# Attention and experts kernel: first stage and attention in one block, slot loads behind second sums, router with x as the moving operand, additions that pass over rows of no token

### What does this kernel compute?

```python
def _L0_attn_ref(x, Wq, bq, Wk, bk, Wv, bv, Wo, bo):      # H = 16 heads of 32
    q, k, v = (proj(Wq, bq), proj(Wk, bk), proj(Wv, bv))
    scores = jnp.einsum('bhqd,bhkd->bhqk', q, k) / jnp.sqrt(jnp.float32(HD))
    scores = scores + _alibi_slopes(H)[None, :, None, None] * distances[None, None, None, :]
    scores = jnp.where(causal, scores, jnp.finfo(scores.dtype).min)
    ctx = jnp.einsum('bhqk,bhkd->bhqd', _softmax(scores), v)
    return ctx.transpose(0, 2, 1, 3).reshape(b, s, d) @ Wo + bo
def _L0_ffn_ref(flat, router_w, norm_w, gate_w, up_w, down_w):   # E = 8, TOP_K = 2, F_E = 256
    router_in = norm_w * (flat * rsqrt(mean(flat * flat) + EPS))
    topw, topi = top_k(softmax(router_in @ router_w.T), TOP_K)
    cw = zeros((T, E)).at[arange(T)[:, None], topi].add(topw / sum(topw))
    a = silu(einsum('td,edf->tef', flat, gate_w)) * einsum('td,edf->tef', flat, up_w)
    return einsum('ted,te->td', einsum('tef,efd->ted', a, down_w), cw) * SCALE
x = L0_attn_x                                              # 2 x 2048 x 512, float32
xn = _layernorm(x, axis=-1)
x = x + _L0_attn_ref(xn, ...) + _L0_ffn_ref(xn, ...)
```

### Which lines change?

- The router's weights, padded with zeros to 128 columns, are held and x moves: 8 matmuls of 512 columns a chunk. VectorE copies the result (`take_rows`) and four transposes turn it back (`turn_logits`).
- The first chunk of x is loaded in four pieces with a semaphore each, and its four transposed parts go to four banks.
- First stage and attention are in one block, without a barrier between them. Head 0's slot is loaded in chunk 5, head 1's in chunk 7, one transfer per projection tile; the maxima of head 0 are spread over tiles from chunk 6's first on, and they are folded, turned and stored before the last value tiles end.
- In attention the loads of the head after next are issued behind the second sums (`kind == "O" and u == 1`), not at the start of a head; the gate and up weights come in 32 pairs of loads, one pair a head, not 8.
- The indirect additions have a bounds check, so rows from T on aren't written, and an empty tile no longer waits for the addition before (`is_gt` for `max`).

```diff
-                project(nc, sb, ps, sem, locals())
+                block = early.enter_context(nc.Block())
+                used = project(nc, sb, ps, sem, locals())
...
-    beside = ((0,) * 2 * G + (3, 3, 3, 2), (0, 3, 3, 3, 2) + (3,) * 6 + (0,))
+    beside = ((0,) * G + (1,) * G + (3,) * TPC, (1, 3, 3, 3, 2, 3, 3, 3, 3, 0, 0, 0))
+    FIRST_ALONE = sum(beside[0][:2 * G])
...
-        rw = sb(ctx, "rw", [P, KD, 2 * E], F32R)
+        rw = sb(ctx, "rw", [P, KD, P], F32R)
...
-            return (mp, xt[:, 0], xt[:, 1])[m % FIRST_BANKS]
+            assert FIRST_ALONE == 4
+            return mp if m < FIRST_ALONE else (xt[:, 0], xt[:, 1], mp)[(m - FIRST_ALONE) % FIRST_BANKS]
...
-        block = ctx.enter_context(nc.Block())
+        block = t["block"]
+        def turned_x(k, first=False):
+            return (xt[:, 0], xt[:, 1], mp[:, :], pr[:, :])[k] if first else xt[:, k % 2]
...
-            sp.dma_start(xs[0][:, :, :], x_rows(0)).then_inc(x_loaded[0], 16)
+            for j in range(TPC):
+                sp.dma_start(xs[0][:, j], x[j * P:(j + 1) * P, :]).then_inc(x_first[j], 16)
...
-                *rows, bias = slot_loads(t, n, r)
-                for dst, src in rows:
-                    sp.dma_start(dst, src).then_inc(st_loaded[r], 16)
                 sp.wait_ge(al_stored, 32)
                 sp.wait_ge(k_ones, r + 1)
-                sp.dma_start(*bias).then_inc(st_loaded[r], 16)
-            def chunk(c, par, load, last=False):
+                for dst, src in slot_loads(t, n, r):
+                    sp.dma_start(dst, src).then_inc(st_loaded[r], 16)
+                    yield
+            def chunk(c, par, load, last=False, slot=()):
 
                 sp.wait_ge(xn_ready, TPC * (c + 1))
                 sp.dma_start(t["xn_d"][bass.ds(c * CH, CH), :].rearrange("(j p) d -> p j d", p=P),
...
                         sp.wait_ge(xn_stored[par], 16 * (c // 2 + 1))
                         sp.dma_start(xs[par][:, :, :], x_rows(c + 2)).then_inc(x_loaded[par], 16)
 
-                    if last and g == 0:
-                        load_slot(1, 1)
+                    if slot and g:
+                        next(slot, None)
+                if last:
+                    for p in range(2):
+                        sp.wait_ge(v_stored[p], 16 + 16 * NCH // B // 2)
+                    sp.dma_start(*values_load(t, 0, 0)).then_inc(t["v_loaded"][0], 16)
+                    sp.wait_ge(q_ones, 1)
+                    sp.wait_ge(m_rows_ready, 1)
+                    for dst, src in maxima_places(t, 0):
+                        sp.dma_start(dst, src).then_inc(m_placed, 16)
                 step = TPC // 2 if last else TPC
                 for j in range(0, TPC, step):
                     sp.wait_ge(v_low_ready, TPC + TPC * c + j + step)
                     store_values(c, par, j, step)
 
-            with nc.sync.Fori(0, NCH // 2 - 1) as i:
-                chunk(2 * i, 0, True)
-                chunk(2 * i + 1, 1, True)
-            sp.wait_ge(al_ready, 1)
-            for part in range(2):
-                sp.dma_start(t["bias_d"][part].rearrange("h (a n) -> (h a) n", n=CH), al[:, part].bitcast(F32)).then_inc(al_stored, 16)
-            load_slot(0, 0)
-            chunk(NCH - 2, 0, False)
-            chunk(NCH - 1, 1, False, last=True)
-            sp.wait_ge(q_ones, 1)
-            sp.wait_ge(m_rows_ready, 1)
-            for dst, src in maxima_places(t, 0):
-                sp.dma_start(dst, src).then_inc(m_placed, 16)
+            for c in range(NCH):
+                slot = load_slot(0, 0) if c == NCH - 3 else load_slot(1, 1) if c == NCH - 1 else ()
+                chunk(c, c % 2, c < NCH - 2, last=c == NCH - 1, slot=slot)
...
-            for w in range(3):
-                w_low(w)
+            w_low(0)
+            w_low(1)
+            pool.wait_ge(xn_ready, 2 * TPC)
+            w_low(2)
             pool.wait_ge(al_loaded, 16)
             nc.gpsimd.tensor_copy(al[:, 0], al_raw[:, :]).then_inc(al_hi_ready, 1)
             pool.wait_ge(al_hi_ready, 1)
             nc.gpsimd.tensor_tensor(al[:, 1], al_raw[:, :], al[:, 0].bitcast(F32), ALU.subtract).then_inc(al_ready, 1)
+            pool.wait_ge(al_ready, 1)
+            for part in range(2):
+                nc.gpsimd.dma_start(t["bias_d"][part].rearrange("h (a n) -> (h a) n", n=CH), al[:, part].bitcast(F32)
+                                    ).then_inc(al_stored, 16)
...
+            def take_rows(c):
+                dve.wait_ge(al_ready, 1)
+                dve.wait_ge(rows_scored, c + 1)
+                nc.vector.tensor_copy(logit_rows[:, :], pr[:, :]).then_inc(rows_taken, 1)
...
-                nc.vector.tensor_copy(halves[:, :, :], pr[:, 0:TPC * 2 * E].rearrange("p (j e) -> p j e", j=TPC)).then_inc(r_used, 1)
+                nc.vector.tensor_copy(halves[:, :, :], pr[:, :].rearrange("p (j n) -> p j n", j=TPC)[:, :, 0:2 * E]).then_inc(r_used, 1)
...
+            nc.vector.memset(rw[:, :, 2 * E:].bitcast(F32), 0.0)
...
+            def fold_maxima():
                 dve.wait_ge(m_taken, NM)
                 nc.vector.tensor_reduce(m_max[:, :], m_part[:, :, :].rearrange("p a q -> p q a"), AX.X, ALU.max
                                         ).then_inc(m_taken, 1)
+            def maxima_rows():
...
+                        take_rows(c)
+                    if last and g == G + 3:
...
                         route(c, par)
+                if not last:
+                    take_rows(c)
                 for j in range(TPC):
                     beside(2 * G + j)
+                    if last and j == 1:
+                        fold_maxima()
+                    if last and j == TPC - 1:
+                        maxima_rows()
                     keep_values(c, j)
                 if not last:
                     route(c, par)
...
-                if m >= FIRST_BANKS:
-                    pe.wait_ge(m_taken, m - FIRST_BANKS + 1)
+                if FIRST_ALONE <= m < FIRST_ALONE + 2:
+                    pe.wait_ge(xl_ready, 2 + KD * NCH)
                 elif m:
-                    pe.wait_ge(xl_ready, 2 + KD * NCH)
+                    pe.wait_ge(m_taken, m if m < FIRST_ALONE else m - FIRST_BANKS + 1)
                 nc.tensor.matmul(first_bank(m)[:, 0:w], q_st[0][0:ROW_MAX, qt * P:(qt + 1) * P],
                                  k_st[0][0:ROW_MAX, k0:k0 + w], start=True, stop=True).then_inc(m_scored, 1)
 
...
                 tile(c, 2 * G + j, lambda k: ((x_hi[par][:, k, rows], w_hi[2][:, k]), (x_lo[par][:, k, rows], w_hi[2][:, k]),
                                                  (x_hi[par][:, k, rows], w_lo[:, 2, k])), maxima)
 
-            def router_tiles(c, par):
+            def router_rows(c, par):
+                pe.wait_ge(rw_ready, 1)
                 pe.wait_ge(r_used, c + 1)
+                for k in range(KD):
+                    for n, part in enumerate((x_hi, x_lo)):
+                        last = nc.tensor.matmul(pr[:, :], rw[:, k], part[par][:, k], start=(k == 0 and n == 0),
+                                                stop=(k == KD - 1 and n == 1))
+                last.then_inc(rows_scored, 1)
+            def turn_logits(c):
+                pe.wait_ge(rows_taken, c + 1)
                 for j in range(TPC):
-                    rows = slice(j * P, (j + 1) * P)
-                    for k in range(KD):
-                        for n, part in enumerate((x_hi, x_lo)):
-                            last = nc.tensor.matmul(pr[:, 2 * E * j:2 * E * (j + 1)], part[par][:, k, rows], rw[:, k],
-                                                    start=(k == 0 and n == 0), stop=(k == KD - 1 and n == 1))
+                    last = nc.tensor.transpose(pr[:, j * P:(j + 1) * P], logit_rows[:, j * P:(j + 1) * P], ident)
                 last.then_inc(r_ready, 1)
 
             pe.wait_ge(consts_loaded, 16)
             for k in range(KD):
-                transpose_x(0, 0, k)
+                transpose_x(0, 0, k, first=True)
 
             def chunk(c, par, ahead, last=False, first_maxima=((),) * NJ):
                 pe.wait_ge(xl_ready, 2 + KD * (c + 1))
...
                     if ahead and g >= G:
                         transpose_x(c + 1, 1 - par, g - G)
                     if last and g == G:
-                        router_tiles(c, par)
+                        router_rows(c, par)
+                    if last and g == G + 2:
+                        turn_logits(c)
                     qk_tile(c, par, g, first_maxima[g])
-                pe.wait_ge(rw_ready, 1)
+                if not last:
+                    router_rows(c, par)
                 for j in range(TPC):
+                    if last and j == 2:
+                        pe.wait_ge(m_taken, M_SLOTS)
+                        nc.tensor.transpose(mp[0:QT, 0:P], m_max[:, :], ident).then_inc(m_scored, 1)
                     v_tile(c, par, j, first_maxima[2 * G + j])
-                if not last:
-                    router_tiles(c, par)
```

(92 more changed lines are left out.)

### What does the profiler show before the change?

How to read it: one execution, slowest core, us unless ns; L and a number is a source line. 1 busy time by engine, 2 the same in 40 slices (tenths; PEclk the granted TensorE clock), 3 DMA queues, 4 the chain that set the end, 5 groups by cost and what they waited for, 6 DMA issues and landing times. The chain is left out here.

```text
span 2050.0 us, 39396 instructions
## 1 busy us (share of the span) xinstructions
PE 1928.7 (94%) x8812; PEld 1447.4 (71%) x8813; DVE 1528.5 (75%) x3463; ACT 1402.3 (68%) x2746; POOL 1376.0 (67%) x1199
## 2 busy tenths in 40 slices
PE   5999999899999999999999999999978989999996
PEld 4888878666676766667666676766745767788874
DVE  6445445788898888888888888888986866666663
ACT  3323321689899898999989999898964325555553
POOL 4121112688888888888888888888967725666664
PEclk9999998899999999999999999999988999999998
DMA  6657766533242422423324242332214775666654
GB/s 220 217 194 267 258 218 195 143 94 86 71 104 54 103 73 75 101 74 89 86 64 113 54 121 54 75 81 54 56 42 150 222 257 89 108 111 106 109 103 71
DMA packets 118489, 243.96 MB, mean 119 GB/s; under 512 B 15920, under 2 KB 52656, under 8 KB 112144
## 3 DMA queue, kind: packets, MB, share of 16 engines
q1 hardware_dynamic: 100464, 206.09, 34.6%
q0 software_dynamic: 17984, 37.38, 10.5%
HBM read 139.28 MB, written 104.21 MB: 119 GB/s over the span
## 5 line engine op out<-in xcount | busy, mean ns | idle before, releaser
L1061 POOL TENSOR_TENSOR probs_lo<-probs,probs_hi 128x512 fp32r<-128x512 f32 x800 | 1010.6, 1292 | 172.2 <-ACT probs L1092 171.8
L1091 ACT ACTIVATE probs_hi<-s_ps 128x512 fp32r<-128x512 f32 x928 | 597.8, 644 | 94.6 <-DVE s_ps L1155 89.0
L1092 ACT ACTIVATE probs<-s_ps 128x512 f32<-128x512 f32 x960 | 595.6, 651 | 0.2 <-DVE s_ps L1155 0.2
L1134 DVE TENSOR_REDUCE m_part<-m_ps 128x1 f32<-128x512 f32 x744 | 490.8, 684 | 11.1 <-PE m_ps L1369 5.6
L1385 PE MATMUL s_ps<-q_st,k_st 100*128 100x512 f32 (+3 forms) x880 | 324.8, 410 | 30.5 <-ACT probs L1092 16.6
L1369 PE MATMUL m_ps<-k_st,q_st 98*128 98x512 f32 (+2 forms) x840 | 281.9, 377 | 0.0
L1403 PE MATMUL o_ps<-probs_hi,v_split 128*96 128x512 f32 (+3 forms) x748 | 280.0, 384 | 1.0 <-POOL probs_lo L1061 0.5
L1404 PE MATMUL o_ps<-probs_lo,v_split 128*96 128x512 f32 (+3 forms) x748 | 270.8, 365 | 0.0
L1131 DVE CUSTOM_DVE_ANT_0 m_ps<-m_ps,mask_row 128x128 f32<-128x128 f32 x496 | 241.7, 497 | 19.2 <-PE m_ps L1369 12.8
L1385 PEld LDWEIGHTS s_ps<-q_st,k_st 100*128 100x128 f32 x880 | 159.8, 191 | 123.9 <-ACT probs L1092 54.4
L545 POOL TENSOR_TENSOR v_rows<-v_raw,v_rows 128x512 fp32r<-128x512 f32 x32 | 41.1, 1285 | 268.4 <-ACT v_rows L601 268.4
(11 more groups left out here) (211 smaller groups left out, 3829.2 us busy)
## 6 DMA issues: line engine op xcount, KB each, us to landing
v_d<-v_rows SPq DMA_DIRECT2D x7, 3072.0 KB, 9.3
v_split<-v_d SPq DMA_DIRECT2D x22, 768.0 KB, 8.2
k_st<-k_hi_d SPq DMA_DIRECT2D x44, 256.0 KB
q_st<-q_hi_d SPq DMA_DIRECT2D x44, 256.0 KB
xs<-in_x SPq DMA_DIRECT2D x8, 1024.0 KB, 6.8
xn_d<-xs SPq DMA_DIRECT2D x8, 1024.0 KB, 11.4
q_hi_d<-qk_hi SPq DMA_DIRECT2D x32, 256.0 KB, 7.3
q_lo_d<-qk_lo SPq DMA_DIRECT2D x32, 256.0 KB, 7.6
```

Of the source, the lines that this page charges most:

```text
L1061: nc.gpsimd.tensor_tensor(*low_operands(u), ALU.subtract).then_inc(lo_ready_pool, 1)
L1091: nc.scalar.activation(probs_hi[:, P_SLOT[u]], scores, ACT.Exp, scale=SCALE)
L1092: nc.scalar.activation(scores if KIND[u] == "Q" else probs[:, P_SLOT[u]], scores, ACT.Exp, scale=SCALE).then_inc(p_ready, 1)
L1134: V.tensor_reduce(top, scores, AX.X, ALU.max).then_inc(m_taken, 1)
```

### How fast was the old version?

| | |
|---|---|
| median of 3 runs | 2050.75 us (2048.54 to 2052.06) |
| profiled execution, its own time | 2051.87 us |
| its span in the profile | 2050.0 us |
| PE busy | 1928.7 us (94%) |
| DVE busy | 1528.5 us (75%) |
| ACT busy | 1402.3 us (68%) |
| POOL busy | 1376.0 us (67%) |
| granted clock, mean | 0.976 |
| additions to the output, L1776 x71 | 122.3 us busy, 81.5 us idle before |

### What was expected?

TensorE was taken as nearly always busy up to about 345 us, through attention and experts, so time off its stream or waits shortens the kernel. 12 + 1.5 + 10 + 10 = 33.5 us takes 2050.75 to 2017; predicted 2018, range 2006 to 2030.

### Did it help?

Change in run time: -2.9%.

The kernel after takes 1991.57 us (median, 1986.56 to 1993.35) against 2051.22 us of the kernel before on the same chip: a ratio of 0.9707, interval 0.9687 to 0.9728, so 60 us less. Forecast were 2018 us, 2006 to 2030. Repeated later beside the experiments the ratio was 0.9727 (0.9707 to 0.9747): 1989.28 against 2047.20 us. The profiled execution has a span of 1991.6 us.

A forecast was written before the change was run, and what follows sets the result against it.

The forecast's parts named there:

- Attention, "I expect nothing": Attention heads: slot loads start later in a head but serve the head after next; no gain, nor from spread expert weights.
- Start, "takes half back": Before the first projection: split x and four banks save perhaps 3 us; TensorE's second wait, for later loads, leaves 1.5 us.
- Router, 12 us, 1.5 a chunk: First stage: 8 wide matmuls and four transposes replace 32 narrow matmuls of 3.86 us, saving 12 us over 8 chunks.
- Boundary, 10 us: Between first stage and attention: the 8.0 us wait for row maxima goes, with about 2 for short waits around it.
- Tail, 10 us: Kernel's end: without order among empty tiles or their writes, last addition starts near 2032 us, 9 us earlier; counted 10.
- The way to the other side: Router and attention: wide products or later loads lower the clock or stall 32 heads, 48 us, ending near 2065; slower 0.03.

### Why was the prediction wrong?

The direction was right and the size was not: 33.5 us were counted and 60 came. The main cause of the difference lies in two places that the forecast priced at nothing and at 1.5 us. In both, TensorE was held up at second hand. In attention, a burst of loads stood in the queue ahead of small stores that ScalarE waits for; at the start, GpSimd's work ran beside VectorE's and stretched it. Undone one at a time in the new kernel, these cost 11 and 10 us (each uncertain by 7) of the 56 us that the change gave on that chip. The last two chunks of the first stage gave another 8.7 us that were not counted; there the cause is shown only in part.

- **Attention, "I expect nothing".** This step failed. It asked only whether the loads come in time for the head after next, which they do, and not what stands behind them in the queue. Before, the 2.3 MB of a head's slot (six loads of 256 KB and 768 KB of values) were issued ahead of the stores of the previous head's last sums; ScalarE may not take new sums until those have landed, and it stood 21.7 us in 26 waits. With the loads behind the second sums those waits are zero and attention is 11.0 us shorter in the first pair of traces; with the loads alone put back at the start of a head the waits were 19.3 us and the kernel took 2000.9 us, 11 us over the kernel after by the ratios. The Trainium skill, "DMA: Bandwidth & Descriptors", section "Queues, rings and completion order", says that a DMA engine consumes the descriptors of one queue in ring order. The waits here agree: a store issued at 714.71 us released ScalarE at 722.04, just after the values, issued at 713.57 with 8.0 us to landing, had landed. Two delays stand in such a wait, the 3.9 us that SyncE takes to issue the loads (710.23 to 714.19) and the time that they take to move; no run tells them apart.
- **Start, "takes half back", 1.5 us.** The term was mis-sized by far: the second wait of TensorE for normalised x fell from 9.8 to 1.6 us, and the end of chunk 0 came 14.5 us earlier (2.4 us of that before the first projection, and some 1.5 of it the router's). The step that failed was the reason given for the 9.8 us, later loads. What stretched them was GpSimd: its third weight split and its memsets ran beside VectorE's normalisation, and four scalings took 4.81 us in place of 1.91. The change moves the split, and the memsets that follow it, behind that normalisation. With the wait that does this taken away, and nothing else, the scalings took 9.33 us, TensorE waited 12.9 us, and the kernel took 2001.8 us, 10 us more by the ratios. The Trainium skill, "SBUF — State Buffer", section "Who interferes with whom", says that GpSimd and VectorE share a port pair, held for a whole instruction, and that tensor_scalar can take it in its two-port mode. The trace agrees, since a tensor_scalar of 4 columns took 2.98 us and ended with GpSimd's split.
- **Router, 12 us, 1.5 a chunk.** The block became shorter as said (3.86 us before, 2.2 after). Chunks 1 to 5 became 6.6 us shorter together, 1.3 each, but that this lies near 1.5 is luck. In the kernel before, the two of these chunks that kept the clock at 1.00 took 38.7 us, and the three whose clock fell behind the narrow matmuls took 40.0, 40.0 and 40.6; in the kernel after all five take 37.9 to 38.6, 38.3 in the mean. So 4.6 of the 6.6 us lie in the falls of the clock, which the forecast didn't price, and only 0.4 us a chunk in the shorter block. Most of the rest of its 1.5 us goes into gaps, as TensorE now waits for VectorE's low part of x (3.7 us in four waits). With the old router put back into the new kernel the falls were back in four chunks and attention started 8 to 9 us later in its trace, but the kernel took 1992.7 us, only 1 us more by the ratio and 3 by the medians, uncertain by 7. Why it rose so little is not settled.
- **Last two chunks of the first stage, of which only the router was priced.** They took 97.5 us before and 85.8 after, 11.7 less, where some 3 had been counted. TensorE stood idle 5.4 us of them before and 2.4 after. Of the 5.4, 4.5 us were behind ScalarE's 8.9 us wait for a store of q, issued behind head 0's slot loads. The other 8.7 us are busy time. The clock fell to 0.50 from 317 to 323 us and to 0.54 from 337.4 to 344, each time behind the router's narrow matmuls and not behind ScalarE's wait; an estimate from these rows puts that at 6 us. How much the loads' places gave is open. With them in bursts in the new kernel it took 2003.5 us, 12.5 us more by the ratios (uncertain by 5.5), and ScalarE waited 38.5 us for the stores of q against 18.4. But these bursts fall differently from those of the kernel before, in which ScalarE had waited no more from 200 us on than in the kernel after (18.0 us against 17.4). What the maxima's new places add was not tried by itself.
- **Boundary, 10 us.** Near: 9.2 us between the last projection and the first score matmul became 1.4, so 7.8 us. A wait of 3.1 us for the row maxima of the next head is new and counts in attention. All this was read from the traces only.
- **Tail, 10 us.** Right in kind, 3 us too large: 7.0 us. The last three additions start 3.4 us apart, and the last starts about 7 us before the end, not 9. How much is the missing order and how much the rows not written was not tried.
- **The way to the other side** said that wide router products could lower the clock and that later loads could stall the heads. Neither came. The granted clock of the first stage was 1.00 in every chunk but one, it was the narrow products behind which it had fallen, and attention got shorter.

Against the forecast, the traces give 11.5 us more in the start and chunk 0, 11.0 in attention and 8.7 in chunks 6 and 7, and less by 0.9 in chunks 1 to 5, 2.2 at the boundary, 3.0 in the tail and 0.2 in output and experts: 24.9 us, the difference between 33.5 and the 58.4 of the two spans. The parts that were undone overlap with others and carry errors of 5.5 to 7.5 us, and the bursts in the new kernel are not those of the old, so they are no sum of their own.

### What carries over to other kernels?

When loads move in a queue, ask first which small store stands behind them and which engine waits for that store; a transfer that is early enough for its own reader can still stop the bottleneck through a third party, and such a wait stands in the view of the waits of the engine that is not the bottleneck. A VectorE instruction that takes many times its usual length in the timeline is a sign to look at what GpSimd does at that moment. A gap in the bottleneck engine should be followed back to the length of the instructions before it, not only to the order in which data was asked for. A term that comes out near its forecast can still have another cause: the router's did, as the chunks one by one and their clocks show.

### What did the runs show of the hardware?

- A row of 32 matmuls of 16 columns starts one every 0.11 us at full clock, though a matmul of 512 columns takes 0.23 us; behind such rows the granted clock fell to about half in some chunks (0.56 from 70.3 to 78.0 us) and stayed at 1.00 in others. Behind the 8 wide router matmuls of the kernel after it stayed at 1.00 in all chunks; with the narrow ones put back it fell in four of eight. In these falls PE was busy throughout, so no idle time came ahead of them. Half speed is the lower of the two levels, 1.2 GHz. The Trainium skill, "TensorE: Matmul & The Clock Gate", section "Part 1: The HAM clock gate", ties the lower level to how busy the engine has been; the narrow matmuls count as busy in the profile and were followed by it all the same.
- With the narrow matmuls in four groups of 8 the clock stayed at 1.00 in three chunks that had had 0.94, 1.00 and 0.96. TensorE's busy time fell by 2.8 us, gaps of 2.5 us came, and the three took 119.1 us against 119.4.
- Memsets of GpSimd, which only write, ran beside VectorE's scaling of four row tiles and stretched it from 1.91 to 9.33 us, while in the kernel before its statistics on the same rows, from 26.68 us on and beside GpSimd's split from 26.63 to 31.26, took 2.47 us, as they do alone.
- Attention in one and the same kernel took 1175.8 us in one execution and 1169.3 in another; a single trace doesn't settle differences of 6 us there.
